# Layer norm ahead of the last gather: from the nodes in stage D to the gathered rows in stage E

## The chip, the cores and the metric

The kernel runs on one core of a Trainium2 chip. Its time is device microseconds (us) from one launch; for the kernel before, the median of three runs is given. One run was also recorded by the hardware profiler, and all rows shown here are from that one execution. TensorE does the matrix products, VectorE (DVE in the rows) elementwise work and reductions, ScalarE (ACT) activations, GpSimd (POOL) writes the descriptors of indirect DMAs, and SyncE (SP) issues plain DMAs.

## The reference

A graph network of four blocks over 100,000 nodes of 64 features and 50,000 edges, each with a layer norm and a relu ahead of it and a residual behind it:

```python
edge_index = jnp.stack([src, dst])
h = jnp.maximum(_layernorm(x, axis=-1), 0.0)
x = x + _L0_gnn_ref(h, ..., src, dst)              # two SAGE layers, mean over neighbours
h = jnp.maximum(_layernorm(x, axis=-1), 0.0)
x = x + _L1_gnn_ref(h, edge_index)                 # plain sum over edges
h = jnp.maximum(_layernorm(x, axis=-1), 0.0)
x = x + _L2_gnn_ref(h, edge_index, edge_type_8, weight, self_loop_w)   # 8 relations, relu
h = jnp.maximum(_layernorm(x, axis=-1), 0.0)
x = x + _L3_gnn_ref(h, edge_weight, edge_index)    # out = segment_sum(h[src] * edge_weight, dst)
return x
```

The layer norm subtracts the mean of a row's 64 features and divides by sqrt(var + 1e-5); it has no weights. A row of `h` depends only on the same row of `x`. The last block reads `h` at the edges' source rows alone.

## The kernel before

The edges are first placed in HBM in order of their destination (once for each of the two directions in use), 392 chunks (T) of 128 edges. Then five stages follow, A and B (the SAGE layers), C (plain sum), D (relations), E (weighted sum). Each is one call of `phase` (L421), a block of its own with barriers around it, and each hands its results on in HBM: `x` under the names X1, X2, X3, and the normed rows `h` as H3, H4, H5. D writes X3 and H5 (L903), E gathers H5 and adds to X3 (L904).

Within a stage GpSimd gathers 392 chunks of 128 rows of 64 floats into the tensor `far` in SBUF, one indirect DMA for each (L569), in 49 groups (NG) of eight (G). When a group has landed, it raises `landed` (L574, for the last group L576); nothing holds the gathers back but their own earlier DMAs. The nodes are worked on in slots, at most one block of 512 nodes (128 partitions, C = 4 nodes each) in a slot; a slot adds K = 3 chunks of edges into its block, and a stage has some 210 slots, in turns of U = 4. Each engine has a list of steps with a lead in slots (`steps`, L503): in pass n an engine does each step for slot n + lead, in the order of the list. In each slot:

- VectorE compares the edges' places with the block (`place`, L715), multiplies the gathered rows with the one-hot columns (`spread`, L722), adds the product's result from PSUM to the running sum (`agg`, `add_up`, L745), and adds the residual (`xn`, `mix`, L771 or L774). With `norm` it also sums (`total`, L778), subtracts the mean (`centre`, L782), sums the squares (`variance`, L787), inverts (`reciprocal`, L791) and scales under a relu (`last`, L795); ScalarE squares (L657) and takes the root (L661).
- TensorE multiplies `place` with `spread` (`front`, L587).
- One queue loads the block's `x` (`xb`, L551) and one stores the results (`store`, L535 to L543): first `x`, then `h`, after waiting for `normed`, or for `mixed` in a stage without norm.

D has more. For each of 196 pairs of chunks (a pair in each of the first passes, 13 slots ahead) VectorE spreads the gathered rows over the eight relations (`by_kind`, L737), TensorE transposes them (L627), ScalarE copies them out (L667), TensorE multiplies them with the relations' weights (L637), and ScalarE writes the messages back to `far` (L672). TensorE also multiplies the block's own `h` (`hb`, L606, L593). The stretch in which pairs run is called the pair stretch below; the last 25 slots have none. In D SyncE issues the four DMAs of a slot: `hb`, `xb`, the store of `x`, the store of `h` (L554 to L557). D's VectorE list (L814) has `mix` with a lead of 2 and `last` with 0.

E has no `norm` and no own product: VectorE's list is `mix` 1, `add_up` 3, `spreading` 5 (L820); the spread of slot 4r waits until group r + 1 has landed (L720), so the last group is asked for by the spread of slot 188, of 213. ScalarE only stores in E (L699), SyncE loads `xb`.

Of the kernel before, what the change touches and what calls it, by code (L numbers as in the profile page):

```python
# [6 lines left out]
C, K, U = 4, 3, 4  # L7
# [413 lines left out]
def phase(nc, io, keepers, tag, a, rows_of, h_of, x_of, weights, bias, x_to, h_to,  # L421
          degrees=False, weighted=False, relational=False, norm=True):

    with ExitStack() as ctx:
# [27 lines left out]
        if norm:  # L452
            xc, sq = sb(q("xc"), [128, U, W]), sb(q("sq"), [128, 2, W])
        ps_sum = [ps(q(f"ps_sum{k}"), [128, 512]) for k in range(2)]
# [18 lines left out]
        gathered, landed = S("gathered"), sem(q("landed"))  # L473
        if degrees:
            clamped, inverse = S("clamped"), S("inverse")
# [17 lines left out]
        def step(n, u, r, stages, pairs):  # L493
            for stage, ahead, *kind_of in stages:
                of_pair = bool(kind_of)
                if isinstance(n, int):
                    m = n + ahead
                    if m >= 0 and (not of_pair or m < NPAIR):
                        stage(m, m % U, m // U)
                elif pairs or not of_pair:  # L500
                    stage(r * U + (u + ahead), (u + ahead) % U, r + (u + ahead) // U)

        def steps(eng, stages):  # L503
# [6 lines left out]
            with_pairs = [s[1] for s in stages if len(s) > 2]  # L510
            begin = 1
            if with_pairs:
                begin = (NPAIR - 1 - U - max(with_pairs)) // U + 1
# [138 lines left out]
        def _(act):  # L652
# [23 lines left out]

            def evacuate(n, u, r):
# [12 lines left out]

            if relational:
                steps(act, [(kinds(0), 12, "pair"), (squares, 2), (kinds(1), 12, "pair"), (root, 1), (evacuate, 6),
                            (receive, 12, "pair")])
            elif norm:
                steps(act, [(root, 0), (squares, 1), *([(evacuate, 3)] if sage else []), (store(act), 0)])
            elif sage:
                steps(act, [(activate, 1), (evacuate, 3), (store(act), 0)])
            else:
                steps(act, [(store(act), 0)])  # L699
# [4 lines left out]
        def _(dve):  # L704
# [6 lines left out]
            def spreading(n, u, r):  # L711
# [10 lines left out]
                v.tensor_tensor(spread[:, u % 2, :, :, :], far[:, bass.ds(c0, K), 0:wide_d].unsqueeze(2).to_broadcast([128, K, C, wide_d]),  # L722
                                hot[:, bass.ds(c0, K), :].unsqueeze(3).to_broadcast([128, K, C, wide_d]), ALU.mult).then_inc(spread_made[u], 1)
# [86 lines left out]

            if degrees:
                steps(dve, [(add_up, 3), (clamp, 3), (spreading, 5), (invert, 3), (average, 3)])
            elif relational:
# [123 lines left out]
```

## Time and profile before

| | us |
|---|---|
| Median of three runs (lowest, highest) | 5482.52 (5471.45, 5534.13) |
| The profiled execution | 5479.58 |
| Its span, first to last instruction | 5477.7 |
| VectorE busy | 4514.5 (82%) |
| TensorE busy | 3814.6 (70%) |
| GpSimd busy | 3021.2 (55%) |
| ScalarE busy | 1267.9 (23%) |

The profiled execution lies within 0.1% of the median. D's first spread is at 3823.1 us and its last at 4850.3 us; E's are at 4883.8 and 5473.9 us. The busy shares are averages over stages with different limits, so each stage is read by itself: in the 40 slices of the page one digit stands for 137 us, D is digits 28 to 35 (counted from 0), E the rest. A start and a length are given for single instructions in a timeline; what stands in square brackets behind one is how long its engine was idle before it, and what ended that. In a group's row, the numbers after the bar are the busy time of the group, the mean length of one in ns, and the idle time before them. Neighbouring instructions of one engine may overlap a little, so a group's mean times its count is more than it takes.

### The profile page before, as it was taken

How to read it: one execution, taken by the hardware profiler on the slowest of the kernel's cores; microseconds unless marked ns; L12 is line 12 of the kernel's file. 1: busy time of each engine (PE TensorE's matmuls, PEld its weight loads, DVE VectorE, ACT ScalarE, POOL GpSimd, SP SyncE). 2: the span in 40 equal slices, each digit the busy share in tenths (PEclk: the TensorE clock that was granted, in tenths of full speed). 3: DMA queues.
4: the chain of work that ended last, by engine and by line, in shares of the span. 5: the costliest groups of instructions: out<-in, count | busy, mean ns of one | idle time of the engine just before them, and what ended most of it. 6: DMA issues, size and time to landing. Idle time of an engine off the chain costs nothing. (4 is left out here: it accounts for less than half of the span.)

```text
span 5477.7 us, 104051 instructions
## 1 busy us (share of the span) xinstructions
PE 3814.6 (70%) x20933; PEld 2800.8 (51%) x20933; DVE 4514.5 (82%) x11507; ACT 1267.9 (23%) x2875; POOL 3021.2 (55%) x2753
## 2 busy tenths in 40 slices
PE   4555541059999977777774555556999999956666
PEld 2111111047777655565553333334999999834444
DVE  7999992047777689999997999996999999967778
ACT  1222220012222222222221111111444444410000
POOL 2777777777772077760007777003888810037774
PEclk9999995579999999999996777777999999988889
DMA  1222210023332245553333444332444433334444
GB/s 44 74 71 74 71 59 2 2 69 98 96 98 82 74 119 143 142 138 118 119 115 96 117 118 115 95 92 71 121 126 127 126 111 106 112 98 115 115 115 111
DMA packets 557148, 533.06 MB, mean 97 GB/s; under 512 B 110098, under 2 KB 512916, under 8 KB 557076
## 3 DMA queue, kind: packets, MB, share of 16 engines
q1 hardware_dynamic: 283652, 277.99, 17.2%
q10 hardware_dynamic: 185616, 188.30, 9.8%
q0 software_dynamic: 87808, 66.01, 7.4%
q8 instruction: 21, 0.34, 0.0%
q14 instruction: 51, 0.42, 0.0%
HBM read 287.56 MB, written 244.35 MB: 97 GB/s over the span
## 5 line engine op out<-in xcount | busy, mean ns | idle before, releaser
L569 POOL DMA_INDIRECT far<-H,edges x1960 | 2222.1, 1134 | 2071.7 <-POOLq L47 1475.9
L587 PE MATMUL C_ps_sum<-C_spread,C_place 128*128 128x256 f32 x1254 | 462.4, 523 | 436.2 <-DVE C_spread L722 406.9
L587 PEld LDWEIGHTS C_ps_sum<-C_spread,C_place 128*128 128x128 f32 x1254 | 298.7, 254 | 600.0 <-DVE C_place L715 364.7
L587 PE MATMUL E_ps_sum<-E_spread,E_place 128*128 128x256 f32 x1278 | 377.2, 442 | 245.4 <-issue 170.6
L587 PE MATMUL A_ps_sum<-A_spread,A_place 128*128 128x260 f32 x1278 | 317.0, 384 | 281.6 <-DVE A_spread L722 281.6
L148 POOL DMA_INDIRECT placed_dst<-load,row x392 | 399.3, 1019 | 188.3 <-issue 119.2
L179 PE MATMUL acc<-block_hot,not_before 128*128 128x208 bf16 x782 | 277.3, 355 | 308.7 <-DVE junk L281 279.2
L148 POOL DMA_INDIRECT placed_src<-load,row x392 | 398.3, 1016 | 119.5 <-issue 119.5
L587 PEld LDWEIGHTS E_ps_sum<-E_spread,E_place 128*128 128x128 f32 x1278 | 261.2, 217 | 361.2 <-issue 248.8
L637 PE MATMUL D_ps_msg<-w_rel,D_kind_turned 128*128 128x64 f32 x3136 | 420.8, 278 | 0.3 <-ACT D_kind_turned L667 0.3
L637 PEld LDWEIGHTS D_ps_msg<-w_rel,D_kind_turned 128*128 128x128 f32 x3136 | 387.9, 195 | 24.9 <-issue 1.7
L179 PEld LDWEIGHTS acc<-block_hot,not_before 128*128 128x128 bf16 x782 | 81.7, 105 | 596.6 <-DVE junk L281 595.1
L587 PEld LDWEIGHTS A_ps_sum<-A_spread,A_place 128*128 128x128 f32 x1278 | 227.5, 191 | 307.1 <-issue 281.8
L281 DVE SCALAR_TENSOR_TENSOR junk<-iota,blk,acc 128x208 f32<-128x208 f32 x784 | 328.7, 420 | 21.8 <-issue 20.5
L587 PE MATMUL D_ps_sum<-D_spread,D_place 128*128 128x256 f32 x1278 | 318.0, 385 | 27.9 <-DVE D_place L715 20.8
L587 PE MATMUL B_ps_sum<-B_spread,B_place 128*128 128x256 f32 x1278 | 313.4, 382 | 27.2 <-DVE B_spread L722 27.2
L680 ACT ACTIVATE A_turned<-A_ps_turn 128x512 f32<-128x512 f32 x211 | 126.0, 597 | 758.5 <-PE A_ps_turn L606 758.5
L181 PE MATMUL acc<-block_hot,before_me 128*128 128x208 bf16 x784 | 297.9, 380 | 1.6 <-DVE block_hot L276 1.6
L617 PE MATMUL B_ps_mix<-w_sage,B_turned 128*128 128x128 f32 x1680 | 298.9, 300 | 0.0
L617 PE MATMUL A_ps_mix<-w_sage,A_turned 128*128 128x128 f32 x1680 | 298.9, 300 | 0.0
L722 DVE TENSOR_TENSOR E_spread<-far,E_hot 128x768 f32 x213 | 202.9, 953 | 105.7 <-POOLq L574 101.2
L715 DVE SCALAR_TENSOR_TENSOR A_place<-edges,base,A_behind 128x384 f32<-128x384 f32 x213 | 131.8, 619 | 162.8 <-issue 162.8
(239 smaller groups left out, 8535.2 us busy)
## 6 DMA issues: line engine op xcount, KB each, us to landing
far<-H,edges POOLq DMA_INDIRECT x1960
D_hb<-H SPq DMA_DIRECT2D x216, 128.0 KB
A_hb<-H SPq DMA_DIRECT2D x213, 128.0 KB
B_hb<-H SPq DMA_DIRECT2D x213, 128.0 KB
D_xb<-X SPq DMA_DIRECT2D x213, 128.0 KB
B_xb<-in_x SPq DMA_DIRECT2D x212, 128.0 KB
E_xb<-X SPq DMA_DIRECT2D x212, 128.0 KB
H<-A_hn ACTq DMA_DIRECT2D x208, 128.0 KB
```

The costliest lines, as they stand in the source:

```text
L148: nc.gpsimd.indirect_dma_start(out=io["tab"][a], out_offset=bass.IndirectOffsetOnAxis(ap=row[:, a, t:t + 1], axis=0), in_=load[a][:, t, :] ...
L179: nc.tensor.matmul(acc[a][:, 0:NBP], not_before[:, :], hot[a][:, (c - 1) % G, :], start=False, stop=True, skip_group_check=True)
L181: nc.tensor.matmul(acc[a][:, 0:NBP], before_me[:, :], hot[a][:, c, :], start=False, stop=True, skip_group_check=True).then_inc(acc_ready[a ...
L281: v.scalar_tensor_tensor(out=junk[a][:, :], in0=iota[:, :], scalar=blk[a][:, bass.ds(t, 1)], in1=acc[a][:, 0:NBP], op0=ALU.is_equal, op1=A ...
L569: nc.gpsimd.indirect_dma_start(out=far[:, c, 0:D], out_offset=None, in_=io[rows_of][0:NB * BLK, :], in_offset=bass.IndirectOffsetOnAxis(ap ...
L587: mm = nc.tensor.matmul(p[:, 0:sums], place[:, u % 2, k, :], spread[:, u % 2, k, :, :].rearrange("p c d -> p (c d)"), start=(k == 0), stop ...
L617: mm = nc.tensor.matmul(half, turned[:, u % 2, 2 * s + j, :], keepers[weights][:, s, :], start=False, stop=(s == 1))
L637: mm = nc.tensor.matmul(ps_msg[u % 2][:, k * D:(k + 1) * D], kind_turned[:, k, j, :], keepers["w_rel"][:, j, :], start=(j == 0), stop=(j = ...
L680: nc.scalar.activation(turned[:, u % 2, :, :], ps_turn[:, :, :], ACT.Copy).then_inc(turn_out[u], 1)
L715: v.scalar_tensor_tensor(out=place[:, u % 2, :, :], in0=edges[:, bass.ds(c0, K), 1:2].to_broadcast([128, K, 128]), scalar=base[:, bass.ds( ...
L722: v.tensor_tensor(spread[:, u % 2, :, :, :], far[:, bass.ds(c0, K), 0:wide_d].unsqueeze(2).to_broadcast([128, K, C, wide_d]), hot[:, bass. ...
```

## The change

D is called without `norm` and without a second result: the sum, centre, squares, variance, root, reciprocal and scaling of its blocks are left out, as is the store of H5, which no longer exists. The store of `x` waits for `mixed`, and `mix` has a lead of 1 in place of 2. E gathers from X3, the rows of `x`, and norms them in `far` in place, a group of eight chunks (128 x 512 numbers) at a time: two reductions, two two-input operations and a reciprocal on VectorE, a square and a root on ScalarE, once in four slots. The spread of slot 4r now waits for `edge_scaled` of group r + 1 in place of its landing. Of group g the steps stand in passes 4g - 16 (`edge_sum`, which waits for the landing), 4g - 15 (`edge_centre`), 4g - 12 (`edge_variance`), 4g - 10 (`edge_invert`) and 4g - 9 (`edge_scale`); on ScalarE in 4g - 14 and 4g - 11. Of stages A, B and C the lists stay as they are.

```diff
+        def step(n, u, r, stages, more):
+            for stage, ahead, *per in stages:
                 if isinstance(n, int):
                     m = n + ahead
-                    if m >= 0 and (not of_pair or m < NPAIR):
+                    if m >= 0 and not per:
                         stage(m, m % U, m // U)
-                elif pairs or not of_pair:
+                    elif m >= 0 and per == ["pair"] and m < NPAIR:
+                        stage(m, m % U, m // U)
+                    elif m >= 0 and per == ["group"] and m % U == 0 and m // U < NG:
+                        stage(m // U)
+                elif not per or (more and per == ["pair"]):
                     stage(r * U + (u + ahead), (u + ahead) % U, r + (u + ahead) // U)
+                elif more and (u + ahead) % U == 0:
+                    stage(r + (u + ahead) // U)
...
+            def edge_squares(g):
+                until(act, edge_centred, g + 1)
+                act.sem_inc(taken, 1)
+                until(act, edge_varied, g)
+                nc.scalar.activation(edge_sq[:, :, :], far[:, bass.ds(g * G, G), 0:D], ACT.Square).then_inc(edge_squared, 1)
+
+            def edge_root(g):
+                until(act, edge_varied, g + 1)
+                nc.scalar.activation(edge_st[:, 0, 2, :], edge_st[:, 0, 1, :], ACT.Sqrt, bias=eps[:, :], scale=1.0 / D).then_inc(edge_rooted, 1)
...
+            of_edges = [(edge_squares, 14, "group"), (edge_root, 11, "group")] if edge_norm else []
             if relational:
-                steps(act, [(kinds(0), 12, "pair"), (squares, 2), (kinds(1), 12, "pair"), (root, 1), (evacuate, 6),
-                            (receive, 12, "pair")])
+                steps(act, [(kinds(0), 12, "pair"), *([(squares, 2)] if norm else []), (kinds(1), 12, "pair"),
+                            *([(root, 1)] if norm else []), (evacuate, 6), (receive, 12, "pair")])
...
             else:
-                steps(act, [(store(act), 0)])
+                steps(act, [*of_edges, (store(act), 0)])
...
                 if relational:
                     until(dve, received, n + U + 1)
                 elif u == 0:
-                    until(dve, landed, r + 2)
+                    until(dve, edge_scaled if edge_norm else landed, r + 2)
                     dve.sem_inc(taken, 1)
...
+            def edge_sum(g):
+                until(dve, landed, g + 1)
+                dve.sem_inc(taken, 1)
+                until(dve, edge_centred, g)
+                v.tensor_reduce(edge_st[:, 0, 0, :], far[:, bass.ds(g * G, G), 0:D], AX.X, ALU.add, negate=True).then_inc(edge_total, 1)
+
+            def edge_centre(g):
+                until(dve, edge_total, g + 1)
+                rows = far[:, bass.ds(g * G, G), 0:D]
+                v.scalar_tensor_tensor(out=rows, in0=edge_st[:, 0, 0, :].unsqueeze(2).to_broadcast([128, G, D]), scalar=1.0 / D, in1=rows,
+                                       op0=ALU.mult, op1=ALU.add).then_inc(edge_centred, 1)
+
+            def edge_variance(g):
+                until(dve, edge_squared, g + 1)
+                v.tensor_reduce(edge_st[:, 0, 1, :], edge_sq[:, :, :], AX.X, ALU.add).then_inc(edge_varied, 1)
+
+            def edge_invert(g):
+                until(dve, edge_rooted, g + 1)
+                dve.sem_inc(taken, 1)
+                until(dve, edge_scaled, g)
+                v.reciprocal(edge_st[:, 0, 3, :], edge_st[:, 0, 2, :]).then_inc(edge_inverse, 1)
+
+            def edge_scale(g):
+                until(dve, edge_inverse, g + 1)
+                rows = far[:, bass.ds(g * G, G), 0:D]
+                v.scalar_tensor_tensor(out=rows, in0=rows, scalar=0.0, in1=edge_st[:, 0, 3, :].unsqueeze(2).to_broadcast([128, G, D]),
+                                       op0=ALU.max, op1=ALU.mult).then_inc(edge_scaled, 1)
+                if isinstance(g, int) and g == NG - 1:
+                    dve.wait_ge(edge_scaled, NG)
+                    dve.sem_inc(edge_scaled, FREED)
...
+            if edge_norm:
+                early, late = [(edge_sum, 16, "group"), (edge_variance, 12, "group")], [(edge_centre, 15, "group"), (edge_invert, 10, "group"), (edge_scale, 9, "group")]
+            else:
+                early, late = [], []
...
-            elif relational:
+            elif relational and norm:
                 steps(dve, [(kinds_hot, 13, "pair"), (mix, 2), (total, 2), (add_up, 3), (centre, 2), (kinds, 13, "pair"), (variance, 1),
                             (reciprocal, 0), (spreading, 5), (last, 0)])
+            elif relational:
+                steps(dve, [(kinds_hot, 13, "pair"), (add_up, 3), (kinds, 13, "pair"), (mix, 1), (spreading, 5)])
...
             else:
-                steps(dve, [(mix, 1), (add_up, 3), (spreading, 5)] if not sage else [(add_up, 3), (spreading, 5)])
+                steps(dve, [(mix, 1), *early, (add_up, 3), *late, (spreading, 5)])
...
-        phase(nc, io, keepers, "D", 0, "H4", "H4", "X2", "own", None, "X3", "H5", relational=True)
-        phase(nc, io, keepers, "E", 0, "H5", None, "X3", None, None, "out", None, weighted=True, norm=False)
+        phase(nc, io, keepers, "D", 0, "H4", "H4", "X2", "own", None, "X3", None, relational=True, norm=False)
+        phase(nc, io, keepers, "E", 0, "X3", None, "X3", None, None, "out", None, weighted=True, norm=False, edge_norm=True)
```

## Rows read from the trace of the kernel before

**Rows 1.** The page, part 2: busy tenths of two engines in 40 slices of the span.
```profile
PE   4555541059999977777774555556999999956666
...
DVE  7999992047777689999997999996999999967778
```

**Rows 2.** Windows: length, PE, PEld, DVE, ACT, POOL busy (count), clock, DMA share, GB/s.
```profile
3820.00:4755.00 935.00, 934.66 (x7014) 859.78 (x7014) 919.89 (x2059) 439.01 (x1130) 480.13 (x360) 1.00 0.40 117
4755.00:4855.00 100.00, 70.98 (x324) 53.67 (x323) 86.05 (x209) 24.03 (x74) 0.00 (x0) 0.90 0.39 124
4910.00:5390.00 480.00, 301.39 (x1014) 208.41 (x1013) 373.05 (x675) 0.00 (x0) 376.99 (x339) 0.89 0.45 115
```

**Rows 3.** Timeline, D's pair stretch: start, length, engine, operation, [idle before].
```profile
3822.62 0.39 PE L606 MATMUL D_ps_turn<-ident,D_hb 128*128 128x128 f32 x2
...
3827.55 0.39 PE L606 MATMUL D_ps_turn<-ident,D_hb 128*128 128x128 f32 x2
...
3829.70 1.23 DVE L737 TENSOR_TENSOR D_by_kind<-far,D_kind 128x1024 f32<-128x1024 f32 x1 [1.84 <-PE D_ps_kind L627]
...
4755.02 0.39 PE L606 MATMUL D_ps_turn<-ident,D_hb 128*128 128x128 f32 x2
```

**Rows 4.** Groups by line and form: two of the five VectorE operations that leave D.
```profile
L782 DVE SCALAR_TENSOR_TENSOR D_xc<-D_st,D_xn 128x256 f32<-128x256 f32 x210 | 88.0, 419 | 0.0
L791 DVE RECIPROCAL D_st<-D_st 128x4 f32<-128x4 f32 x208 | 35.0, 168 | 0.5 <-ACT D_st L661 0.5
```

**Rows 5.** Timeline of SyncE's DMA queue, first and last stores of D's last 25 slots.
```profile
4756.17 0.36 SPq L542 DMA_DIRECT2D X<-D_xn  x1
...
4853.64 0.35 SPq L542 DMA_DIRECT2D X<-D_xn  x1
4854.09 0.38 SPq L542 DMA_DIRECT2D H<-D_hn  x1
```

**Rows 6.** Timeline of E: first and last gather; VectorE's first, a late and the last spread.
```profile
4860.28 2.36 POOL L569 DMA_INDIRECT far<-H,edges  x1 [450.75 <-POOLq L47]
...
4883.79 0.96 DVE L722 TENSOR_TENSOR E_spread<-far,E_hot 128x768 f32 x1 [18.05 <-POOLq L574]
...
5416.21 0.95 POOL L569 DMA_INDIRECT far<-H,edges  x1 [0.30 <-issue]
...
5420.78 0.96 DVE L722 TENSOR_TENSOR E_spread<-far,E_hot 128x768 f32 x1 [4.44 <-POOLq L576]
...
5473.36 0.61 DVE L715 SCALAR_TENSOR_TENSOR E_place<-edges,base,E_behind 128x384 f32<-128x384 f32 x1
5473.89 0.95 DVE L722 TENSOR_TENSOR E_spread<-far,E_hot 128x768 f32 x1
```

**Rows 7.** Windows of line L569 alone, in C, D, E: length, GpSimd busy (gathers), clock, DMA.
```profile
2920.00:3280.00 360.00, 279.85 (x264) 0.72 0.43 117
3900.00:4340.00 440.00, 358.62 (x268) 1.00 0.44 126
4910.00:5390.00 480.00, 376.99 (x339) 0.89 0.45 115
```

**Rows 8.** Groups, placement stage: longer forms of the operations, and ScalarE's table loads.
```profile
L286 DVE TENSOR_REDUCE mean<-x 128x16 f32<-128x1024 f32 x49 | 59.4, 1212 | 0.0
L302 DVE RECIPROCAL inverse<-root 128x16 f32<-128x16 f32 x49 | 12.4, 253 | 0.0
L204 ACT ACT_TABLE_LOAD x49 | 62.9, 1283 | 260.0 <-DVE h L307 242.7 <-PEq L47 17.3
```

**Rows 9.** Timeline: gathers that start inside a VectorE operation, two pairs.
```profile
2961.59 0.42 DVE L795 SCALAR_TENSOR_TENSOR C_hn<-C_xc,C_st 128x256 f32<-128x256 f32 x1
2961.72 1.11 POOL L569 DMA_INDIRECT far<-H,edges  x1 [0.30 <-issue]
...
2967.15 0.42 DVE L778 TENSOR_REDUCE C_st<-C_xn 128x4 f32<-128x256 f32 x1
2967.35 0.94 POOL L569 DMA_INDIRECT far<-H,edges  x1 [0.30 <-issue]
```

More of the change, by code:

```diff
@@ L421, in phase @@
 def phase(nc, io, keepers, tag, a, rows_of, h_of, x_of, weights, bias, x_to, h_to,
-          degrees=False, weighted=False, relational=False, norm=True):
+          degrees=False, weighted=False, relational=False, norm=True, edge_norm=False):
     with ExitStack() as ctx:
@@ L473, in phase @@
         gathered, landed = S("gathered"), sem(q("landed"))
+        if edge_norm:
+            edge_total, edge_centred, edge_squared, edge_varied, edge_rooted, edge_inverse, edge_scaled = (
+                sem(q(n)) for n in ("edge_total", "edge_centred", "edge_squared", "edge_varied", "edge_rooted", "edge_inverse", "edge_scaled"))
         if degrees:
@@ L509, in steps @@
                 step(n, n % U, n // U, stages, True)
[L510 removed]
+            counted = [s[1] for s in stages if len(s) > 2]
             begin = 1
[L512 to L513 removed]
+            if counted:
+                begin = (NPAIR - 1 - U - max(counted)) // U + 1
                 with eng.Fori(1, begin) as i:
@@ L689, in activate @@
                 nc.scalar.activation(hn[:, u, :], ps_mix[u % 2][:, 0:W], ACT.Relu).then_inc(mixed[u], 1)
+            of_edges = [(edge_squares, 14, "group"), (edge_root, 11, "group")] if edge_norm else []
             if relational:
-                steps(act, [(kinds(0), 12, "pair"), (squares, 2), (kinds(1), 12, "pair"), (root, 1), (evacuate, 6),
-                            (receive, 12, "pair")])
+                steps(act, [(kinds(0), 12, "pair"), *([(squares, 2)] if norm else []), (kinds(1), 12, "pair"),
+                            *([(root, 1)] if norm else []), (evacuate, 6), (receive, 12, "pair")])
             elif norm:
-                steps(act, [(root, 0), (squares, 1), *([(evacuate, 3)] if sage else []), (store(act), 0)])
+                steps(act, [(root, 0), (squares, 1), *of_edges, *([(evacuate, 3)] if sage else []), (store(act), 0)])
+            elif degrees:
+                steps(act, [(activate, 1), (evacuate, 3), (store(act), 0)])
             elif sage:
-                steps(act, [(activate, 1), (evacuate, 3), (store(act), 0)])
+                steps(act, [(evacuate, 3), (store(act), 0)])
             else:
-                steps(act, [(store(act), 0)])
+                steps(act, [*of_edges, (store(act), 0)])
             if not relational:
@@ new lines, in spreading @@
+                picks = hot[:, bass.ds(c0, K), :].unsqueeze(3).to_broadcast([128, K, C, wide_d])
+                v.tensor_tensor(spread[:, u % 2, :, :, :], rows, picks, ALU.mult).then_inc(spread_made[u], 1)
+            def edge_sum(g):
[3 more added lines that the diff above has]
+                v.tensor_reduce(edge_st[:, 0, 0, :], far[:, bass.ds(g * G, G), 0:D], AX.X, ALU.add, negate=True).then_inc(edge_total, 1)
@@ L878, in sb @@
             return ctx.enter_context(nc.sbuf_tensor(name, shape, dt))
-        for name in ("H0", "H1", "X1", "H3", "X2", "H4", "X3", "H5"):
+        for name in ("H0", "H1", "X1", "H3", "X2", "H4", "X3"):
             io[name] = nc.dram_tensor(name, (NROWS, D), fp32).ap()
```

12 lines of the change are left out of this document (6 added, 6 removed).

## The prediction

> **What bounds the kernel now.** I read the page first: its slices show TensorE and VectorE both at nine tenths or more through D (digits 28 to 34), and VectorE at only six to eight tenths in E [rows 1]. A stage in which two engines are full must be taken apart before anything is subtracted from one of them. So I next took windows of D and E, then the timelines at their ends, then the groups.
>
> In D's pair stretch VectorE is busy 920 of 935 us and TensorE 935 [rows 2]; the second figure alone proves little, as the ends of matmuls are modelled. The timeline settles it. The stretch opens before the norm steps have begun, and there VectorE has time to spare: it waits 1.84 us for TensorE's transposes. TensorE's `turn` comes once in a pass. The first distance is 3827.55 - 3822.62 = 4.93 us, and from the first to the last of 190 there are 189 distances in 4755.02 - 3822.62 = 932.4 us, 4.933 each [rows 3]. The norm's arrival on VectorE did not lengthen a pass by a hundredth. TensorE sets the pace; VectorE only nearly does.
>
> In D's last 25 slots neither is full: TensorE 71 and VectorE 86 of 100 us [rows 2]. SyncE's queue runs there without a break: 24 distances between stores of `x` in (4853.64 - 4756.17) = 97.5 us, 4.06 us each, and the second store adds 0.45 us to each [rows 5]. The queue is the bound there.
>
> In E the gathers set the pace: 392 issued back to back, 391 distances in (5416.21 - 4860.28), 1.422 us each or 11.37 a group; nothing can hold them but themselves. VectorE is busy 373 of 480 us [rows 2], and waits 4.44 us for the last group before the spread of slot 188; 24 more slots follow in (5473.89 - 5420.78) = 53.1 us, 2.213 each [rows 6].
>
> **The change, part by part.** *D, pair stretch.* Five VectorE operations leave each slot, four like the 419 ns one and one of 168 [rows 4], some 1.8 us, with two of ScalarE. TensorE hides all of it: saving 0. If that cover were gone, VectorE's 15 idle us in 935 [rows 2] say that it would have shown at once. One DMA less for each slot is beside the path too.
>
> *D, last 25 slots.* The queue issues three DMAs in place of four: 24 x 0.45 = 10.8 us less. VectorE, at 86 us for some 25 slots or 3.5 each, sheds 1.8 and TensorE needs 71 / 25 = 2.9; both stay under 4.06 - 0.45 = 3.61, so the queue stays last. Its store also no longer waits for `last` of its own pass but for a `mix` one pass earlier, so it enters this part with a lead of up to a pass. I take 3 us for it, between 0 and 8 (a pass of 4.93 and the wait behind it). E starts earlier by **14 us** (11 to 19).
>
> *E, price of a group.* The two-input form takes 419 ns at 256 elements [rows 4] and a reduction the same 0.42 us [rows 9]; at 1024 a reduction takes 1212 [rows 8]. Between them lie 1.03 ns an element, so 684 ns at 512 for either form. The reciprocal lies between 168 and 253: 200 [rows 4, 8]. Full lengths: 4 x 684 + 200 = 2.94 us. Neighbours overlap by 0.08 (5473.36 + 0.61 against 5473.89) [rows 6]: 2.54 net. With four slots at 2.213, VectorE needs 8.85 + 2.54 = 11.39 us for a group. Today's gathers give one each 11.37: a dead heat.
>
> *E, the gathers.* [...] A gather takes 0.94 us; one that starts 0.13 us into C's scaling takes 1.11 instead, one that starts inside a reduction 0.94 [rows 9]. The change adds two two-input operations to a group, 1.37 of 11.4 us, so 12% of the gathers start in one, with a wait of some 0.2 us (half of 0.68, less the first tenth or so). That is 392 x 0.12 x 0.2 = **+10 us**, a group at 11.57. From both sides: nothing at all, or below that, C's pace of 360 / 264 = 1.364 us (-23), up to D's pace of 440 / 268 = 1.642 (+86) [rows 7]. I take the value near E's own pace, since spreads and places, the long blockers, keep their share of the time.
>
> *E, the tail.* The last group was needed by the spread of slot 188; now its sum stands in pass 176, whose spread is slot 181. Behind the last landing there were 53.1 us to the last spread. Now: sum, the variance of group 47, `agg` and `place` to the spread of 181, 2.1 us; 31 more slots at 2.213, 68.6; and in them the centre, variance, inverse and scale of group 48 and the inverse and scale of 47, 2.6. That is 73.3, so **+20 us**. This holds while the gathers pace E. ScalarE's share, a square and a root for each group, hides between `edge_centre` and `edge_variance` (three passes) and `edge_variance` and `edge_invert` (two); uncovered, the square would cost some 0.7 us a group.
>
> *ScalarE's tables.* In the placement stage a table load of 1283 ns precedes the squares [rows 8]; the page has none in B, C and D, which use the same two functions. So 0. Were there two a group, 2.6 of 11.4 us on an engine with only stores to issue, the passes between would cover them. [...]
>
> **Sum.** -14 + 10 + 20 = +16 us on the profiled execution: 5479.6 + 16 = 5496. It stands 3 us under the median of the runs, 5482.5, so for the median **5498 us**, +0.3%.
>
> **The rivals.**
> *Slower: the gathers are held back.* VectorE's stream becomes nearly unbroken, as in D, and gathers fall into step with its blockers: at D's 1.642 us E grows by 86, not 10. Total +92, **5575 us**. For it: D is VectorE's fullest stretch and has the slowest gathers [rows 2, 7]. Against it: C's VectorE is busy too [rows 1], and its gathers run at 1.364; D's own long blocker, `by_kind`, is not in E. It decides, in the sense of over 1% slower (5537), from 39 us more than my sum, a gather of 1.422 + 49 / 392 = 1.55 us. [...]
> *Slower: VectorE paces E.* Full lengths without overlap make 8.85 + 2.94 = 11.8 us a group, with a break of 0.5 for the new waits 12.3. The first spread then comes 37 us behind the first gather (23.5 today [rows 6], a group of 11.4 and the first norm), pass 176 after 45.25 x 12.3 = 557 more, at 594; the last landing is at 560.5 + 10 = 570.5. So +24: **5522 us**. It decides from (570.5 - 37) / 45.25 = 11.8 us a group.
> *A little faster: no hold at all.* Gathers at C's pace: -14 - 23 + 20 = -17, **5466 us**. For it only C's row [rows 7]; against it that VectorE's idle time in E, when a gather takes its shortest, goes away.
> *Faster: TensorE does not bound D after all.* Weight loads fill 860 of 935 us, 92% [rows 2]. If that were TensorE's true need, a pass would be 4.54 us: 189 x 0.39 = 74 off, **5424 us**. Against it stand the passes of equal length with and without VectorE's load [rows 3].
>
> **How the numbers follow.** Chances: my forecast 0.60 (its own range 5480 to 5525), gathers held back 0.14, VectorE paces E 0.13, a little faster 0.07, TensorE not the bound 0.06. A change of under about 1%, 55 us, can't be told from none on this kernel. Over 1% faster is the last case alone, 0.06. Over 1% slower is most of the first rival, 0.12, and the upper end of the second, 0.05: 0.17. Within 1%: 0.77. The range leaves out the last case, the full price of the first rival and little else: 5462 to 5548.
>
> **What would show it.** In the profile after: `turn` distances of 4.933 us in the pair stretch with VectorE now waiting for transposes in each pass; three DMAs a slot at about 3.6 us at D's end and E's first gather about 14 us earlier, near 4846; new operations of about 0.68 us in E; the gathers' mean distance 1.45 us; 73 us between the last landing and the last spread; no table load in E. The prediction is wrong if passes of D fall below 4.9 us, if gathers in E take over 1.55, or if VectorE in E never waits for `landed` and its group exceeds 11.8 us.

## The result, and the profile after

The changed kernel takes 5549.47 us (median of 13 runs, 5536.73 to 5559.52); the kernel before, run beside it, 5478.65 us (13 runs, 5467.01 to 5534.13). The ratio is 1.0123, with a 95% interval of 1.0104 to 1.0143: slower by about 71 us, where I had forecast 16. The profiled execution took 5559.52 us (span 5557.7), 10 above the median of its kernel.

The page's slices of the changed kernel, as [rows 1] for the one before:
```profile
PE   4555540069999787777764564548999999745556
...
DVE  7999982057777699999979999995666666568888
```
In D (digits 28 to 33) VectorE has fallen from nine tenths to six and TensorE stays at nine. In E (digits 36 to 38) VectorE has risen from seven to eight, and TensorE has fallen from six to five: E gets through less work in a microsecond, though VectorE is busier.

Windows of D's pair stretch, D's end and the steady part of E; columns as [rows 2]:
```profile
3830.00:4763.00 933.00, 933.00 (x6989) 858.60 (x6989) 646.15 (x1128) 347.16 (x756) 474.26 (x355) 1.00 0.33 92
4763.00:4852.00 89.00, 62.68 (x324) 49.10 (x323) 52.02 (x91) 12.13 (x26) 0.00 (x0) 0.95 0.33 102
4920.00:5380.00 460.00, 260.69 (x852) 179.63 (x852) 397.07 (x747) 33.50 (x72) 373.13 (x286) 0.87 0.37 101
```
**D's pair stretch.** VectorE is busy 646 of 933 us, 69% in place of 98%, and the passes have the same length. TensorE's turns in the timeline, answering to [rows 3], and VectorE's waits, at the start of the stretch and in its middle:
```profile
3835.57 0.39 PE L616 MATMUL D_ps_turn<-ident,D_hb 128*128 128x128 f32 x2
...
3840.50 0.39 PE L616 MATMUL D_ps_turn<-ident,D_hb 128*128 128x128 f32 x2
...
4763.03 0.39 PE L616 MATMUL D_ps_turn<-ident,D_hb 128*128 128x128 f32 x2
```
```profile
3837.72 1.23 DVE L792 TENSOR_TENSOR D_by_kind<-far,D_kind 128x1024 f32<-128x1024 f32 x1 [1.83 <-PE D_ps_kind L637]
3842.65 1.23 DVE L792 TENSOR_TENSOR D_by_kind<-far,D_kind 128x1024 f32<-128x1024 f32 x1 [1.83 <-PE D_ps_kind L637]
...
4301.56 1.22 DVE L792 TENSOR_TENSOR D_by_kind<-far,D_kind 128x1024 f32<-128x1024 f32 x1 [1.50 <-PE D_ps_kind L637]
```
The kernel before, in the middle of the stretch:
```profile
4303.84 1.22 DVE L737 TENSOR_TENSOR D_by_kind<-far,D_kind 128x1024 f32<-128x1024 f32 x1
```
The first distance is 3840.50 - 3835.57 = 4.93 us, and from the first row to the last there are 188 of them in 927.5 us, 4.933 each. The waits of 1.83 us at the start prove nothing yet, as the kernel before has one of 1.84 there [rows 3]. In the middle it had none, and there the work taken from VectorE has become a wait of 1.50 us in each pass for TensorE's transposes.

**D's end.** From the last turn of the pair stretch to E's first gather it now takes 4852.78 - 4763.03 = 89.8 us, against 4860.28 - 4755.02 = 105.3 [rows 3, 6]: 15.5 less. SyncE's queue at its end, as [rows 5]:
```profile
4843.61 0.36 SPq L552 DMA_DIRECT2D X<-D_xn  x1
4844.80 0.33 SPq L561 DMA_DIRECT2D D_hb<-H  x1
4845.90 0.33 SPq L561 DMA_DIRECT2D D_xb<-X  x1
4847.06 0.36 SPq L552 DMA_DIRECT2D X<-D_xn  x1
```
Three DMAs a slot, 4847.06 - 4843.61 = 3.45 us apart.

**E.** The timeline at its ends, as [rows 6]:
```profile
4852.78 2.36 POOL L579 DMA_INDIRECT far<-X,edges  x1 [440.64 <-POOLq L47]
...
4889.96 0.95 DVE L747 TENSOR_TENSOR E_spread<-far,E_hot 128x768 f32 x1
...
5475.38 1.35 POOL L579 DMA_INDIRECT far<-X,edges  x1 [0.31 <-issue]
...
5479.71 0.69 DVE L753 TENSOR_REDUCE E_edge_st<-far 128x8 f32<-128x512 f32 x1 [0.73 <-POOLq L586]
...
5553.85 0.95 DVE L747 TENSOR_TENSOR E_spread<-far,E_hot 128x768 f32 x1
```
From the first gather to the last there are 391 distances, which add up to 5475.38 - 4852.78 = 622.6 us, **1.592 each** against 1.422: 66.7 us more. From the last gather to the last spread it takes 78.5 us against 57.7, 20.8 more.

VectorE's new operations in E (groups by line and form), and what VectorE waits for in E from 4920 to 5400 us (engine, line, what was awaited: us in total, times, longest):
```profile
L753 DVE TENSOR_REDUCE E_edge_st<-far 128x8 f32 x43 | 29.5, 685 | 55.1 <-POOLq L584 53.7 <-issue 0.2
L774 DVE SCALAR_TENSOR_TENSOR far<-far,E_edge_st 128x512 f32 x43 | 29.4, 684 | 0.0
L758 DVE SCALAR_TENSOR_TENSOR far<-E_edge_st,far 128x512 f32 x43 | 29.4, 683 | 0.0
L769 DVE RECIPROCAL E_edge_st<-E_edge_st 128x8 f32<-128x8 f32 x49 | 9.6, 195 | 0.0
```
```profile
DVE E_edge_st L753 <- POOLq L584: 45.3, 21, 4.0
```
Each new operation costs about what it was priced at (684 and 200 ns), and VectorE still waits for gathered groups, 45 of 480 us. So VectorE does not pace E; the gathers do, and they have become slower.

**The whole difference** of the two profiled executions, 79.9 us: +8.0 until the last turn of D's pair stretch (4763.03 against 4755.02; 188 passes take 927.5 us in both, so it arose ahead of them), -15.5 at D's end, +66.7 in the distances of the gathers, +20.8 in the tail. One term is far from its forecast.

### The profile page after: what moved, and what is told of

Read it like the earlier page. It is cut to its first block and busy times, and to the rows that moved or that the text cites. A ratio compares the mean times of both kernels' runs of the same rounds, so it can differ in the third digit from the quotient of the medians.

```text
span 5557.7 us, 102588 instructions
## 1 busy us (share of the span) xinstructions
PE 3826.3 (69%) x20933; PEld 2810.7 (51%) x20933; DVE 4324.6 (78%) x10706; ACT 1211.8 (22%) x2554; POOL 3082.5 (55%) x2753
## 5 line engine op out<-in xcount | busy, mean ns | idle before, releaser
L579 POOL DMA_INDIRECT far<-H,edges x1568 | 1779.0, 1135 | 1509.2 <-POOLq L47 1032.6
L579 POOL DMA_INDIRECT far<-X,edges x392 | 504.8, 1288 | 559.8 <-POOLq L47 440.6
L792 DVE TENSOR_TENSOR D_by_kind<-far,D_kind 128x1024 f32<-128x1024 f32 x196 | 240.0, 1224 | 305.9 <-PE D_ps_kind L637 305.6
```

Of the source, the lines that this page charges most:

```text
L579: nc.gpsimd.indirect_dma_start(out=far[:, c, 0:D], out_offset=None, in_=io[rows_of][0:NB * BLK, :], in_offset=bass.IndirectOffsetOnAxis(ap ...
L792: v.tensor_tensor(by_kind[:, u % 2, :, :].rearrange("p k (r d) -> p k r d", d=D), far[:, bass.ds(m * 2, 2), 0:D].unsqueeze(2).to_broadcast ...
```

## The experiments

I began with three theories. The blocker theory, that of my own term and of the first rival: instructions with two SBUF inputs hold the gathers, and the two new ones add to it. The busy theory: any VectorE work in place of idle time slows a gather. The source theory: `X3`, or what D leaves behind, is slower to gather from than `H5` was. Where a time is of one run, keep in mind that the 13 runs of the kernel before lie 16 us apart even without their highest.

**1. E without the norm on gathered rows.** The edge norm is left out; D is as after.
```diff
-phase(... "E", ..., weighted=True, norm=False, edge_norm=True)
+phase(... "E", ..., weighted=True, norm=False)
```


> The changed kernel with edge_norm off in E: the gathered rows of x are used as they are, so the layer norm ahead of the last block is left out. D is that of the changed kernel. Blocker theory (gathers are held back by VectorE's operations that read two SBUF operands, and it was the edge norm that added to them): the mean distance of E's gathers goes back from 1.592 us to 1.42, E from its first gather to its last spread takes 614 us as in the kernel before, and D's end keeps its 15 us gain, so the run takes about 5465 us. Source theory (gathering from X3, which SyncE's loads of xb read too, is slower than gathering H5): the distance stays near 1.59 and the run near 5530 us.


Measured: 5468.03 us in one run (before beside it 5481.06), first gather at 4851.81, mean distance 1.414, tail (last gather to last spread) 57.9 us. The gathers from `X3` are as fast as those from `H5`: the source theory falls. D's side of the change alone is worth about 13 us by this one run each, a difference no larger than the spread of such runs.

**2. D as before, E as after.**
```diff
-phase(... "D", ..., "X3", None, relational=True, norm=False)
+phase(... "D", ..., "X3", "H5", relational=True)
```


> D as in the kernel before, with its norm and the store of H5 (which nothing reads now); E as in the changed kernel. D and E should add: no gain at D's end, so its last SyncE store comes about 99 us behind the last turn of the pair stretch in place of 84, E takes 701 us, the run about 5565 us, 15 more than the changed kernel. If TensorE did not set the pace of D's pair stretch, turn distances would differ from 4.933 us with the norm in and out; I expect 4.933 in both.


Measured: 5567.57 us in one run, distance 1.585, tail 77.1. The whole loss is in E, and D's side does not bear on it; the passes of D's pair stretch take 4.933 us with the norm in as well.

**3. Centre and scale as reductions.** Both two-input operations become reductions of the same rows, which are then neither centred nor scaled.
```diff
-v.scalar_tensor_tensor(out=rows, in0=edge_st[...], scalar=1.0 / D, in1=rows, ...)
+v.tensor_reduce(edge_st[:, 1, 0, :], rows, AX.X, ALU.add)
-v.scalar_tensor_tensor(out=rows, in0=rows, scalar=0.0, in1=edge_st[...], ...)
+v.tensor_reduce(edge_st[:, 1, 1, :], rows, AX.X, ALU.add)
```


> The changed kernel with edge_centre and edge_scale each replaced by a tensor_reduce over the same 512 elements into a spare tile: rows are neither centred nor scaled, so this part of the norm is left out, but VectorE has as many operations of the same length, and only one SBUF operand in each. Blocker theory: gathers in E at 1.42 to 1.48 us, the run 5495 to 5515 us (the later need of the last group, +20, and D's -15 stay). Busy theory (any VectorE work in place of idle time slows a gather): distance stays at 1.55 to 1.6, the run at 5540 to 5560.


The two new reductions in the groups of E's steady part:
```profile
L759 DVE TENSOR_REDUCE E_edge_st<-far 128x8 f32 x36 | 24.5, 679 | 0.0
...
L775 DVE TENSOR_REDUCE E_edge_st<-far 128x8 f32 x35 | 23.8, 681 | 0.0
```
Measured: 5554.73 us, distance 1.584 us. That is 40 us above the range that the blocker theory gave, and inside that of the busy theory. With no new two-input operation in E at all, and one-input operations of the same length in their place, the gathers are nearly as slow as after. The new blockers are not the cause, and the mechanism of my own term falls.

**4. The reductions cut to next to nothing.** Both read one element of a row instead of 64, so sum and variance are left out but for it.
```diff
-v.tensor_reduce(..., far[:, bass.ds(g * G, G), 0:D], AX.X, ALU.add, negate=True)
+v.tensor_reduce(..., far[:, bass.ds(g * G, G), 0:1], AX.X, ALU.add, negate=True)
-v.tensor_reduce(..., edge_sq[:, :, :], AX.X, ALU.add)
+v.tensor_reduce(..., edge_sq[:, :, 0:1], AX.X, ALU.add)
```


> The changed kernel with both reductions of the edge norm cut to one element of 64 in each row (sum and variance are left out but for that element), about 0.1 to 0.2 us in place of 0.68; centre and scale stay. Blocker theory: these two alone carry the slowdown, so gathers stay slow, 1.5 to 1.6 us, and the run takes 5520 to 5550 us. Busy theory: half of the added time is gone, so about half of the slowdown, 1.50 us and 5510. If instead the slowdown comes from how VectorE's operations fall against the gathers in time, the distance may land anywhere between 1.42 and 1.65 without following the added length.


Measured: 5547.31 us, distance 1.567; a reduction now takes 166 and 155 ns. Here it is the busy theory that misses (1.50 us and 5510 expected): about 1.0 us of work less in a group brought the distance down by 0.025 only. So neither the new blockers (run 3) nor the amount of new work (run 4) sets the hold.

**What holds a gather.** A gather that nothing holds takes 0.94 us (0.945 in the mean), and 0.30 lie between two: 1.25. What a gather is longer than 0.945 I call its hold. For each kernel the gathers that start between 4920 and 5390 us (in the five lower rows 5380) are sorted by the VectorE operation that runs 0.1 us after their start. The number before a cross is how many start there, the one behind it their mean hold in us; the total in the last column also counts those begun in `xn`. The lower rows belong to runs further down.

| kernel | mean distance, all 391 | in `spread` | in `place` | in the new two-input ones | total hold, us / gathers |
|---|---|---|---|---|---|
| before | 1.422 | 104 x 0.46 | 90 x 0.10 | none | 58 / 330 |
| after | 1.592 | 102 x 0.59 | 44 x 0.93 | 40 x 0.11 | 105 / 291 |
| centre, scale as reductions | 1.584 | 87 x 0.62 | 60 x 0.85 | none | 105 / 293 |
| reductions cut | 1.567 | 120 x 0.52 | 29 x 1.21 | 51 x 0.08 | 102 / 295 |
| after, `add_up` between | 1.480 | 125 x 0.38 | 30 x 0.68 | 74 x 0.08 | 75 / 308 |
| after, `behind` in PSUM | 1.463 | 109 x 0.55 | 58 x 0.00 | 33 x 0.11 | 73 / 310 |
| after, both in PSUM | 1.357 | 87 x 0.00 | 77 x 0.00 | 53 x 0.50 | 39 / 337 |
| after, shorter leads | 1.531 | 93 x 0.57 | 59 x 0.48 | 35 x 0.17 | 87 / 299 |
| before, both in PSUM | 1.267 | 128 x 0.00 | 89 x 0.00 | none | 5 / 350 |

In the kernel after, the two new two-input operations account for 4 of the 105 us. The rest is in `spread` and `place`, which are not new: those begun in `spread` went from 48 to 60 us in all, and those begun in `place` from 9 to 41. A gather begun in `place` is now held for 0.93 us in place of 0.10, with the new blockers and, as the third row shows (0.85), without them.

So I formed the **phase theory**: the old blockers do it, since VectorE's stream has hardly a break left, they run into one another, and gathers fall where the chain catches them. The timeline shows such a case. After, two gathers and VectorE's operations around them:
```profile
5021.89 1.89 POOL L579 DMA_INDIRECT far<-X,edges  x1 [0.30 <-issue]
...
5023.88 0.61 DVE L738 SCALAR_TENSOR_TENSOR E_place<-edges,base,E_behind 128x384 f32<-128x384 f32 x1
5024.09 2.42 POOL L579 DMA_INDIRECT far<-X,edges  x1 [0.30 <-issue]
5024.41 0.95 DVE L747 TENSOR_TENSOR E_spread<-far,E_hot 128x768 f32 x1
5025.28 0.42 DVE L829 TENSOR_TENSOR E_xn<-E_agg,E_xb 128x256 f32<-128x256 f32 x1
```
The gather at 5024.09 takes 2.42 us, a hold of 1.48. It began in `place` and is kept through `spread` and `xn`, which follow without a gap (each starts 0.08 before the end of the last) and all read two SBUF inputs; `xn` ends at 5025.70, and the gather 0.81 later. Of the 44 gathers begun in `place`, 27 are kept so, with holds of 1.42 to 1.50.

Before, such a `place` with a gather 0.49 us ahead of its end (in the case above 0.40):
```profile
5378.04 0.62 DVE L715 SCALAR_TENSOR_TENSOR E_place<-edges,base,E_behind 128x384 f32<-128x384 f32 x1 [0.50 <-issue]
5378.17 1.30 POOL L569 DMA_INDIRECT far<-H,edges  x1 [0.30 <-issue]
...
5378.57 0.95 DVE L722 TENSOR_TENSOR E_spread<-far,E_hot 128x768 f32 x1
```
It is let go with the end of `place`, a hold of 0.36, though `spread` and `xn` follow just as closely. What differs is what lies ahead: here VectorE had stood idle for 0.50 us. I counted this for all gathers of the window that were held by 0.05 us or more and had begun in `place` or `spread`. Every one of these holds ends 0.13 us (within 0.02) ahead of the end of some VectorE operation, so it can be told whether the gather was kept on into the next. Where VectorE had worked for less than 2.1 us without a break (each operation starting before the last had ended) when the gather began, none was: 0 of 120 before, 0 of 21 after. Where it had worked longer, 20 of 23 before and 86 of 111 after were. That is the sense in which the missing breaks cost time.

They are not the whole condition. After, two gathers began at the same place in the same sequence, 0.35 us ahead of the end of a `place` that follows the centre without a gap, and one took 1.16 us, the other 2.37:
```profile
5121.70 0.60 DVE L738 SCALAR_TENSOR_TENSOR E_place<-edges,base,E_behind 128x384 f32<-128x384 f32 x1
5121.95 1.16 POOL L579 DMA_INDIRECT far<-X,edges  x1 [0.30 <-issue]
```
```profile
5096.70 0.61 DVE L738 SCALAR_TENSOR_TENSOR E_place<-edges,base,E_behind 128x384 f32<-128x384 f32 x1
5096.96 2.37 POOL L579 DMA_INDIRECT far<-X,edges  x1 [0.30 <-issue]
```
What decides between the two is not shown.

**5. `add_up` ahead of `mix` in E.** The order alone; no operation is added or removed. `agg`, which reads PSUM, now comes before `xn` in a pass.
```diff
-steps(dve, [(mix, 1), *early, (add_up, 3), *late, (spreading, 5)])
+steps(dve, [(add_up, 3), (mix, 1), *early, *late, (spreading, 5)])
```


> The changed kernel with VectorE's list in E reordered: add_up ahead of mix, so that a pass runs add_up, mix, edge steps, place, spread. Same operations, same lengths; after spread comes add_up, which holds nothing, and not xn. Theory of the old blockers in a chain (a gather caught in place waits through spread and xn, 1.5 us): the longest holds shrink from 1.5 to 1.1 us and the distance falls to about 1.45 to 1.52 us, run 5500 to 5530 us. Busy theory: unchanged, 1.59 us, 5550 us.


Now `spread` is followed by `agg`, and the chain of `place`, `spread` and `xn` can't form.
```profile
4920.00:5380.00 460.00, 272.06 (x930) 187.08 (x930) 428.57 (x812) 35.99 (x77) 366.15 (x309) 0.91 0.41 110
```
Measured: 5513.42 us in one run, distance 1.480. VectorE is busier than after, 429 of 460 us (window above, columns as [rows 2]), and yet 309 gathers go by instead of 286: 36 us off the kernel (one run; E itself is 42 us shorter) by order alone, as the phase theory has it. The busy theory, which expected no change, falls. The longest hold of a gather begun in `place` is 0.95 us here, 1.50 after.

**6 to 8. `hot` and `behind` in PSUM.** `spread` reads `hot` and `place` reads `behind`; held in PSUM, they leave each of the two with one SBUF input. First in the kernel after (both), then in the kernel before (both), then in the kernel after with `behind` alone.
```diff
-hot = sb(q("hot"), [128, NCH, C])
-behind = sb(q("behind"), [128, 128])
+hot = (ps if weighted else sb)(q("hot"), [128, NCH, C])
+behind = (ps if weighted else sb)(q("behind"), [128, 128])
```


> The changed kernel with two of E's tensors, hot and behind, held in PSUM in place of SBUF; nothing is left out. place and spread then read one SBUF operand and one from PSUM, as add_up does, inside which no gather has been longer than 0.95 us. Theory of the old blockers (the gathers are held by place, spread and xn, and the edge norm only changed how these fall against them): nearly all holds go, the mean distance of E's gathers falls from 1.59 to 1.25 to 1.32 us, and VectorE (11.2 to 11.4 us a group against 10 to 10.6) paces E: 213 x 2.16 + 49 x 2.5 + 35 to the first spread, 620 to 640 us in place of 701, the run 5470 to 5490 us. Busy theory (gathers slow with the share of time in which VectorE works at all): the distance stays at 1.55 or more, the run near 5550 us.

> The kernel before with E's hot and behind in PSUM. Theory of the old blockers: gathers at 1.25 to 1.30 us in place of 1.42, still the pace of E, so 391 x 0.12 to 0.17 = 47 to 66 us less: 5415 to 5435 us. Busy theory: 1.42 us and 5480 us as before.

> The changed kernel with only behind in PSUM, so that place reads one SBUF operand and spread still two. In the changed kernel gathers that start in place carry 41 of 104 us of hold in E's steady part, up to 1.5 us each as spread and xn follow at once, those that start in spread 60. If place itself holds them: distance 1.40 to 1.48 us, run 5485 to 5520 us. If the hold comes from the spread that follows place: little change, 1.55 to 1.60 us and 5540 to 5555 us.


Measured: after with both, 5481.32 us (10 runs), ratio to before 1.0007, 95% interval 0.9996 to 1.0018. Before with both, **5420.53 us** (4 runs, 5413.34 to 5423.44), ratio 0.9903, interval 0.9884 to 0.9922. After with `behind` alone, 5498.54 us in one run. The window of E for the second and then for the first of them:
```profile
4920.00:5380.00 460.00, 298.44 (x1093) 205.01 (x1093) 398.60 (x730) 0.00 (x0) 335.63 (x350) 0.95 0.50 129
```
```profile
4920.00:5380.00 460.00, 282.83 (x978) 194.38 (x978) 446.06 (x855) 37.84 (x81) 357.32 (x338) 0.91 0.44 117
```
And the timeline of the first, a gather begun in `place`, one in `spread` (both free) and one begun with the centre, which still reads two SBUF inputs:
```profile
5000.01 0.68 DVE L758 SCALAR_TENSOR_TENSOR far<-E_edge_st,far 128x512 f32 x1
5000.02 1.49 POOL L579 DMA_INDIRECT far<-X,edges  x1 [0.30 <-issue]
...
5001.14 0.94 DVE L747 TENSOR_TENSOR E_spread<-far,E_hot 128x768 f32 x1
5001.82 0.94 POOL L579 DMA_INDIRECT far<-X,edges  x1 [0.30 <-issue]
...
5002.84 0.56 DVE L738 SCALAR_TENSOR_TENSOR E_place<-edges,base,E_behind 128x384 f32<-128x384 f32 x1
5003.06 0.94 POOL L579 DMA_INDIRECT far<-X,edges  x1 [0.30 <-issue]
```
What follows. With one SBUF input fewer, not one of 381 gathers begun in `place` or `spread` was held in the two kernels with both in PSUM (164 in the one, 217 in the other; greatest hold 0.02). With `behind` alone in PSUM, those begun in `place` are free and those in `spread` are held as before. The old blockers are thus shown to be the cause, by taking it away. That neighbours and order, and not new blockers, made their price rise is what runs 3 and 5 show.

Two things remain. The kernel after gains 68 us by it and stands level with the kernel before, but 61 us behind the kernel before with the same operands. VectorE is now busy 446 of 460 us and paces E, at 460 / 163 = 2.82 us a slot (163 spreads in the window), 11.29 a group, while its gathers stand at 1.357 (1.25 to 1.32 expected), 10.9 a group. Behind the last gather there are 94.8 us to the last spread. My second rival, VectorE as the pace of E, is what holds in this kernel, though at less than the 11.8 us it was priced at. And the new blockers, harmless after, hold gathers for 0.50 us once the old ones are gone.

The nine kernels of the table agree on which operations hold: in their windows no gather begun in `agg` or in a reduction is held by more than 0.02 us, and in the kernel before those begun in `spread` are held for 0.46 us in the mean. Nor does a hold end with the operation in which it began: a gather is held through three (the row at 5024.09).

**9. D's load of `hb` issued by ScalarE,** in the kernel after: SyncE is left with two DMAs a slot.
```diff
-steps(sp, [*([(fetch_block(h_of, hb, ...), own_ahead)] if own else []),
+steps(sp, [*([(fetch_block(h_of, hb, ...), own_ahead)] if own and not relational else []),
-                (evacuate, 6), (receive, 12, "pair")])
+                (evacuate, 6), (receive, 12, "pair"), (fetch_own, LEAD)])
```


> The changed kernel with D's loads of hb issued by ScalarE's queue in place of SyncE's; nothing is left out. Queue theory (SyncE's three DMAs a slot, 3.5 us, set the pace of D's last 25 slots): SyncE issues two, 2.4 us, and TensorE (about 2.35 us a slot) or VectorE (2.2) becomes the bound. From the last turn of the pair stretch to E's first gather there are 89.8 us in the changed kernel; with 25 slots about 1.1 us shorter I expect 60 to 65. E stays as slow as in the changed kernel, so the run takes about 5525 us. If engines and not the queue set that pace, the 89.8 us stay.


SyncE's queue in D's end:
```profile
4801.19 0.36 SPq L552 DMA_DIRECT2D X<-D_xn  x1
4802.38 0.33 SPq L561 DMA_DIRECT2D D_xb<-X  x1
4803.54 0.35 SPq L552 DMA_DIRECT2D X<-D_xn  x1
```
Measured: first gather at 4824.93, 67.4 us behind the last pair turn in place of 89.8; the kernel 5523.15 us in one run. By the rows, a slot of D's end is now 2.35 us, as against 3.45, so the queue was what bounded D's end. Its gathers stood at 1.567 us, so some 10 us of this run's gain are E's and not the move's.

**10. The same move in the kernel before with PSUM operands,** to see whether it adds to run 7.


> The kernel before with E's hot and behind in PSUM (5420.5 us in its own run) and D's loads of hb on ScalarE's queue. In D's last 25 slots SyncE then issues three DMAs (2.9 us) and VectorE with its norm steps, 3.66 us a slot, is the bound in place of the queue's 4.06: 8 to 10 us less, 5411 us. If the engines had set the pace there already, 5420 us.


Measured: 5435.14 us (4 runs), ratio 0.9924 (0.9908 to 0.9941), against 0.9903 (0.9884 to 0.9922) without the move: no gain, where 8 to 10 us had been expected. By the medians it is 15 us slower, but the intervals overlap. The traces tell it more surely: D's end does shorten, from 105 to 98 us, but a pass of the pair stretch takes 5.033 us in place of 4.933 (188 distances each), 19 us in all, and E's first gather comes 14 us later than in run 7. ScalarE's group of kind copies in D's pair stretch, with the move and in the kernel before:
```profile
L667 ACT ACTIVATE D_kind_turned<-D_ps_kind 128x512 f32<-128x512 f32 x368 | 217.9, 593 | 199.8 <-PE D_ps_kind L627 186.3 <-issue 13.5
```
```profile
L667 ACT ACTIVATE D_kind_turned<-D_ps_kind 128x512 f32<-128x512 f32 x375 | 222.1, 592 | 17.0 <-PE D_ps_kind L627 2.0
```
ScalarE now stands waiting ahead of its copies for 200 us, where it had 17 before. That alone is not the cause of the longer passes: in run 9 ScalarE waits there just as long (189 us of 860), and the passes keep their 4.933 us. What the two kernels differ in is D's norm, with VectorE busy 915 of 947 us in the pair stretch (643 of 927 in run 9), and two more operations in ScalarE's list. Why the passes grew is not shown.

**11. Everything at once,** in the kernel after: PSUM operands, `hb` on ScalarE, and centre and scale on ScalarE, eight activations a group with bias and scale (VectorE works out variance and bias from the two sums), with leads of 13 to 10.
```diff
+for c in range(G):
+    last_one = nc.scalar.activation(one, one, ACT.Relu, bias=edge_st[:, 1, 2, c:c + 1], scale=edge_st[:, 1, 1, c:c + 1])
```


> The changed kernel, hot and behind of E in PSUM, D's hb loads on ScalarE, and the edge norm rewritten: the variance from the sum and the sum of squares of the raw rows, centring, scaling and relu in eight ScalarE activations a group, leads of 13 to 10. VectorE then adds some 1.7 us a group in place of 2.5 to E. If VectorE paces E there (11.2 us a group with PSUM), E falls from 625 us to 580 to 590, and D's end gives 25 us: 5410 to 5425 us. If the gathers pace it after all, E takes 575 us and more where ScalarE's work holds them.


Measured: 5495.95 us (5 runs), ratio 1.0041 (1.0027 to 1.0056): a miss by some 71 us or more. The gathers do run at 1.267, but now they don't set the pace; E takes 661.9 us and its tail alone 167. Window and waits of E:
```profile
4920.00:5380.00 460.00, 280.39 (x894) 193.97 (x894) 393.08 (x822) 132.75 (x371) 305.53 (x319) 0.85 0.37 108
```
```profile
ACT E_edge_st L696 <- DVE E_edge_st L780: 201.9, 38, 5.7
ACT far L703 <- DVE E_edge_st L787: 127.1, 37, 3.5
...
DVE E_place L755 <- issue: 58.7, 98, 0.8
```
No engine is full. In each group the statistics go from ScalarE to VectorE and back twice, and on both engines other work of the passes stands behind these waits. Which of the steps paces E was not settled.

**12. Shorter leads for the norm,** in the kernel after: sum 12, variance 10, centre 12, inverse 9, squares 12, root 10, in place of 16, 12, 15, 10, 14, 11.


> The changed kernel with the edge steps closer together: sum and centre in pass 4g - 12, variance in 4g - 10, inverse and scale in 4g - 9 (ScalarE's in 4g - 12 and 4g - 10). Same work, last group needed four passes later. Tail term: the distance from the start of the last gather to the last spread falls from 78.5 us by four slots, 8.7 us, to 70. The gathers' distance may shift either way with how VectorE's operations now fall, between 1.5 and 1.62 us; at 1.59 the run takes 5541 us.


Measured: 5509.47 us in one run. The tail from the last gather to the last spread is 67.8 us against 78.5, so 10.7 of the 40 us come from the leads (8.7 expected). Another 24 come from the gathers, at 1.531 us: the centre now stands right behind the sum in a pass, another order, another phase. The expectation had left this open, at 1.5 to 1.62 us, without saying which way. The rest lies ahead of E, where the profiled executions differ as well.

## Why the prediction was off, point by point

- **TensorE sets the passes of D: right.** 4.933 us with five VectorE operations and one DMA fewer; the wait for transposes in each pass, 1.50 us in the middle of the stretch, is the predicted sign.
- **D's end, -14: right, it was 15.5.** Three DMAs at 3.45 us a slot; the first gather came 7.5 us earlier on the clock of the profile (4852.78, where I had said near 4846) and 15.5 earlier counted from the last pair turn. Run 9 shows the queue as the bound.
- **Price of the new operations: right,** 675 to 685 ns and 195. First spread 37.2 us behind the first gather (37 forecast). "A dead heat" of VectorE at 11.39 us a group: once `place` and `spread` held no gather, VectorE paced E at 11.29.
- **The tail, +20: right.** From the last group's sum to the last spread 5553.85 - 5479.71 = 74.1 us against 73.3. Its cause, the leads, is borne out by run 12.
- **No table load in E: right,** the trace has none behind the placement stage.
- **The gathers, +10: this step failed.** It measured +66.7, and not its size alone was off. I had multiplied the share of time that the *new* two-input operations take by a mean wait in each, and that part was about right: 40 gathers of 291 began in one, with 0.11 us each. For the hold itself the forecast has one row, 1.11 us in place of 0.94 [rows 9]; the window of C in the kernel before [rows 7] has 27 gathers begun in the scaling, held for 0.16 us in the mean, and 21 begun in the centre, 0.20, against 51 begun in a reduction, 0.00. But I had put the change in the *old* blockers at nothing, "since spreads and places, the long blockers, keep their share of the time". Their share even fell, from 55 to 48% of E's steady part. What they cost did not stay: a gather begun in `place` went from 0.10 to 0.93 us of hold, since it was now kept through `spread` and `xn` as well, and more of those begun in `spread` were kept through `xn`. Run 3 leaves the new blockers out and keeps the loss; run 6 takes the hold out of the old ones and the loss goes. And "nothing can hold them but themselves" was not so even before the change, where holds made 58 of 470 us.
- **The rival "the gathers are held back" was the case.** Its mechanism ("fall into step with its blockers", a stream nearly unbroken), its bound (1.55 us a gather; 1.592 came) and its sign were right; its full price, D's 1.642, was too high, 86 us against 66.7. I gave it 0.14. By my own sign, gathers over 1.55 us, my forecast was wrong. [rows 7] had carried the warning: of three stages with the same gather, the one with the fullest VectorE was slowest by 0.2 us. I set it aside because D's own long blocker isn't in E; yet `place`, `spread` and `xn` in a row are longer, 1.82 us against 1.23.
- The median came out 1.5 us above the upper end of the range, 5548: with a rival priced at 5575 and decided at 5537, the range should have reached farther into it.

The sum with the measured term: 5496 + 56.7 (gathers) - 1.5 (D's end) + 0.8 (tail) + 8.0 (ahead of the pair stretch, in no step of the change) = 5560, the profiled execution's 5559.5.

## What to carry to other kernels

Where a stage is paced by gathers that GpSimd issues, don't price added VectorE work by its own length or form: list the VectorE instructions that read two SBUF inputs, look which of them follow one another without a gap, and reckon with gathers held through the whole chain once VectorE has hardly a break, as here for up to 1.50 us. With one operand of `place` and of `spread` in PSUM neither held a gather any more, and VectorE was no slower for it (1% off the kernel before, the fastest version found). An operation that reads PSUM, set between them, cut the chain: the longest hold of a gather begun in `place` fell from 1.50 to 0.95 us. A term worked out as a mean over phases assumes that the two streams meet at random. Here they did not, with 27 of the 44 gathers begun in `place` held by nearly the same 1.42 to 1.50 us, and the row of the fullest stage (1.642 us) came nearer to the measured 1.592 than my mean did (1.45).

## What the runs showed of the hardware that I had not expected

- A gather's issue was held through several of VectorE's two-SBUF-input instructions that follow one another: up to 1.50 us through `place`, `spread` and `xn` together. It happened only where VectorE had worked for at least 2.1 us without a break (106 of 134 held gathers before and after; 0 of 141 with less). The moment within `place` does not decide it: with 0.35 us of `place` left, holds of 0.22 and of 1.43 us occur.
- With an operand in PSUM VectorE was no slower: in E's window of the kernel after, `place` went from 607 to 594 ns, `spread` from 951 to 944.
- In D's end nearly all DMAs of SyncE's queue started 1.10 to 1.27 us behind the one before, with three a slot (after) and with two (run 9), and about one in each turn of four slots 1.66 to 1.92 us behind it; only the store of `h` came 0.45 us behind the store of `x` before it [rows 5].
- The same DMA moved to ScalarE's queue cost nothing in one kernel (4.933 us a pass) and 0.10 us in each of 188 passes in another, with D's norm in it.
